# Attention scores as four products of 32 columns instead of one of 128

**Trace summary.** One profiled execution on the slowest core, in us unless ns is written; L12 is line 12 of the kernel. 1 busy time (PEld: TensorE's weight loads), 2 busy tenths in 40 slices (PEclk: granted clock), 3 DMA queues, 4 the chain that ended last, 5 costly groups with the idle time before them and its releaser, 6 DMA issues.

```text
span 192.7 us, 4878 instructions; the slowest of 8 cores (190.7 to 192.7 us)
## 1 busy us (share of the span) xinstructions
PE 175.5 (91%) x1744; PEld 103.0 (53%) x1744; DVE 145.0 (75%) x315; ACT 119.9 (62%) x256; POOL 76.6 (40%) x157
## 2 busy tenths in 40 slices
PE   6879999899899999999999998999999979878960
PEld 6854756755455544444454464455576534356950
DVE  0458999699999999999989988999950150338563
ACT  3244630601379888789699857999865576943412
POOL 3375840226143856773431314335130274223053
PEclk9999999999999999999999999999999996999997
DMA  5983736796331600000000000000000001100003
GB/s 130 240 266 92 222 115 133 165 248 171 97 90 51 153 8 3 1 4 3 4 1 3 4 0 0 4 0 6 5 0 1 3 2 54 54 3 0 2 0 109
DMA packets 12030, 11.79 MB, mean 61 GB/s; under 512 B 1285, under 2 KB 11494, under 8 KB 12006
## 3 DMA queue, kind: packets, MB, share of 16 engines
q1 hardware_dynamic: 12006, 11.48, 22.6%
HBM read 7.09 MB, written 4.19 MB: 59 GB/s over the span
## 4 chain that ended last, share of the span: by engine, by line
PE 61%; DVE 22%; POOL 5%; issue 4%; ACT 2%; DMA 2%; POOLq 0%; SPq 0%; DVEq 0%; ACTq 0%
DVE mx L909 17%; PE bank L1376 15%; PE bank L1159 12%; PE bank L1286 8%; PE bank L1151 7%; PE bank L1309 6%; PE bank L1419 3%; DMA x_sb<-in_x 2%; PE bank L1385 2%; POOL rdev L654 2%; DVE stats L799 2%; POOL z L771 2%; PE bank L1294 2%; PE bank L1397 1%; PE bank L1410 1%
## 5 line engine op out<-in xcount | busy, mean ns | idle before, releaser
L1072 ACT ACTIVATE probs<-bank 128x512 f32<-128x512 f32 (+2 forms) x160 | 79.5, 555 | 26.1 <-PE bank L1309 25.1
L909 DVE TENSOR_REDUCE mx<-bank 128x1 f32<-128x512 f32 (+3 forms) x160 | 89.6, 626 | 4.0 <-PE bank L1294 2.2
L1286 PE MATMUL bank<-k_stack,q_stack 48*128 48x512 f16 (+3 forms) x192 | 48.6, 328 | 2.5 <-DVE mx L909 0.8
L1376 PE MATMUL bank<-probs,v_padded 128*32 128x256 f32 (+2 forms) x640 | 46.5, 372 | 2.0 <-POOL probs L733 0.8
L1309 PE MATMUL bank<-q_stack,k_stack 50*128 50x256 f16 (+3 forms) x288 | 46.7, 276 | 0.2 <-issue 0.2
L1286 PEld LDWEIGHTS bank<-k_stack,q_stack 48*128 48x128 f16 x192 | 15.7, 93 | 31.4 <-issue 15.7
L733 POOL TENSOR_SCALAR_AFFINE_SELECT probs<-probs 128x512 f32<-128x512 f32 x32 | 20.6, 644 | 28.4 <-ACT probs L1072 28.4
L1294 PE MATMUL bank<-mask 64*128 64x128 f16 (+1 forms) x192 | 22.8, 216 | 0.0
L1376 PEld LDWEIGHTS bank<-probs,v_padded 128*32 128x32 f32 x640 | 14.1, 108 | 14.3 <-issue 11.4
L1309 PEld LDWEIGHTS bank<-q_stack,k_stack 50*128 50x128 f16 x288 | 16.0, 94 | 6.2 <-issue 5.9
L1294 PEld LDWEIGHTS bank<-mask 64*128 64x128 f16 x192 | 15.1, 95 | 2.6
(11 more groups left out here) (123 smaller groups left out, 247.7 us busy)
## 6 DMA issues: line engine op xcount, KB each, us to landing
k_stack<-k_parts SPq DMA_DIRECT2D x16, 96.0 KB, 3.3
q_stack<-q_parts SPq DMA_DIRECT2D x16, 96.0 KB, 3.7
k_parts<-parts_k SPq DMA_DIRECT2D x4, 256.0 KB, 4.3
q_parts<-parts_q SPq DMA_DIRECT2D x4, 256.0 KB, 4.1
out<-zo SPq DMA_DIRECT2D x3, 256.0 KB, 2.2
x_sb<-in_x SPq DMA_DIRECT2D x2, 256.0 KB, 3.7
x_sb<-in_x SPq DMA_DIRECT2D x1, 512.0 KB, 7.8
cos_sb<-in_cos SPq DMA_DIRECT2D x2, 256.0 KB, 6.6
```

The lines of the kernel that those rows point to most:

```text
L909: dve.tensor_reduce(mx[:, n % 2, half, at:at + tiles * (number - 1) + 1:tiles], bank[:, 0:number * w].rearrange("p (h w) -> p h w", h=numb ...
L1072: act.activation(probs[:, U % RING, heads[0]:heads[-1] + 1:2, 0:w], banks[S2_BANKS[slot]][:, 0:w * len(heads)] .rearrange("p (h t) -> p h ...
L1286: ins = pe.matmul(banks[S1_BANKS[slot]][:, k * w:(k + 1) * w], q_st[base:base + STACK, pair, t * P:(t + 1) * P], k_st[base:base + STACK, p ...
L1376: ins = pe.matmul(banks[ACC][VW * h:VW * (h + 1), o + part * w:o + (part + 1) * w], v_pad[:, j, g * HG + h, :], probs[:, U % RING, h, part ...
```

**Old kernel.**

- time, median of 3 runs (us): 194.12 (193.83 to 194.99)
- profiled execution: span of the slowest core (us): 192.7 (cores: 190.7 to 192.7)
- TensorE matmul busy (us, instructions): 175.5 (91%), 1744
- TensorE weight load busy (us, instructions): 103.0 (53%), 1744
- VectorE busy (us): 145.0 (75%)
- ScalarE busy (us): 119.9 (62%)
- GpSimd busy (us): 76.6 (40%)
- share of the chain that ended last: TensorE 61%, VectorE 22%

**Task.**

```python
xn = layernorm(x) * gamma + beta
q, k, v = heads(xn @ Wq + bq), heads(xn @ Wk + bk), heads(xn @ Wv + bv)
q, k = rope(q), rope(k)
scores = einsum('bhid,bhjd->bhij', q, k) / sqrt(16)        # L = 1024, 16 heads
probs = softmax(scores with -1e9 above the diagonal)
x = layernorm(x + x + (probs @ v) @ Wo + bo)
xr, xk = mixes of x with the row before it
out = layernorm(x + x + sigmoid(xr @ W_r.T) * (relu(xk @ W_k.T)**2 @ W_v.T))
```

**Modification.** Every score product, mask product and clock-keeping product with 128 columns of weights is given as four, each with 32 columns of weights, that write the four groups of 32 partitions of the same bank. The moving operand of the four is the same. A mask product of a strip takes only the half of the mask in which the strip lies, so a diagonal tile has one round of four mask products instead of two products in turn. The model that fixes the order counts the mask at 128 columns a head instead of 192.

```diff
+STRIP = 32
+STRIPS = P // STRIP
...
-                    end = stream(i % 2, len(heads) * (w + diagonal * 192) / 2400 + 0.022)
+                    end = stream(i % 2, len(heads) * (w + diagonal * P) / 2400 + 0.022)
...
-                        return len(heads) + 2 * diagonal
+                        return len(heads) + diagonal
...
-                        ins = pe.matmul(banks[S1_BANKS[slot]][:, k * w:(k + 1) * w],
-                                        q_st[base:base + STACK, pair, t * P:(t + 1) * P],
-                                        k_st[base:base + STACK, pair, half * CH:half * CH + w],
-                                        start=(k == 0), stop=(not diagonal), skip_group_check=True)
+                        for c in range(STRIPS):
+                            at = t * P + c * STRIP
+                            ins = pe.matmul(banks[S1_BANKS[slot]][c * STRIP:(c + 1) * STRIP, k * w:(k + 1) * w],
+                                            q_st[base:base + STACK, pair, at:at + STRIP],
+                                            k_st[base:base + STACK, pair, half * CH:half * CH + w],
+                                            start=(k == 0), stop=(not diagonal), skip_group_check=True)
...
-                        j = k - number
-                        ins = pe.matmul(area[:, :, w - P + j * HALF:w], mask[base:base + HALF, 0, j, :],
-                                        mask[base:base + HALF, 1, j, j * HALF:].unsqueeze(1)
-                                        .to_broadcast([HALF, number, P - j * HALF]),
-                                        start=False, stop=(j == 1), skip_group_check=True)
+                        for c in range(STRIPS):
+                            j = c * STRIP // HALF
+                            ins = pe.matmul(area[c * STRIP:(c + 1) * STRIP, :, w - P + j * HALF:w],
+                                            mask[base:base + HALF, 0, j, c * STRIP:(c + 1) * STRIP],
+                                            mask[base:base + HALF, 1, j, j * HALF:].unsqueeze(1)
+                                            .to_broadcast([HALF, number, P - j * HALF]),
+                                            start=False, stop=True, skip_group_check=True)
...
-                    ins = pe.matmul(banks[S2_BANKS[slot]][:, k * w:(k + 1) * w],
-                                    k_st[base:base + STACK + SHIFT, pair, j * P:(j + 1) * P],
-                                    q_st[base:base + STACK + SHIFT, pair, t0 * P + o:t1 * P], start=True, stop=True)
+                    for c in range(STRIPS):
+                        at = j * P + c * STRIP
+                        ins = pe.matmul(banks[S2_BANKS[slot]][c * STRIP:(c + 1) * STRIP, k * w:(k + 1) * w],
+                                        k_st[base:base + STACK + SHIFT, pair, at:at + STRIP],
+                                        q_st[base:base + STACK + SHIFT, pair, t0 * P + o:t1 * P], start=True, stop=True)
```

More of the change, by code:

```diff
@@ L1322, in keep_awake @@
                     for base, bank in ((0, S2_BANKS[2]), (HALF, ACC)):
-                        ins = pe.matmul(banks[bank][:, :], q_st[base:base + STACK, 0, 0:P], k_st[base:base + STACK, 0, 0:CH],
-                                        start=True, stop=True, skip_group_check=True)
+                        for c in range(STRIPS):
+                            ins = pe.matmul(banks[bank][c * STRIP:(c + 1) * STRIP, :],
+                                            q_st[base:base + STACK, 0, c * STRIP:(c + 1) * STRIP],
+                                            k_st[base:base + STACK, 0, 0:CH], start=True, stop=True, skip_group_check=True)
                         if bank != ACC:
```

**After the run.** Change in run time: +2.7%.

The changed kernel takes 200.12 us (median; 199.31 to 203.46) against 194.18 us for the kernel before on the same chip: 1.027 times as long, with a 95% interval of 1.0216 to 1.0324. It is slower. The ratio compares fast executions alone; the one at 203.46 us was in a slower state of the chip and is left out.

A forecast was written before the change was run, and what follows sets the result against it. VectorE and TensorE were both taken as full between 60 and 100 us. About 194 us, plus 2 for added instructions, minus 1 for cheaper masks, gave 195.0 us, with a range of 190.8 to 201.5 us.

The forecast's parts named there:

- the price of the added instructions: TensorE, narrow scores and masks: 724 products become about 2,500, each with a weight load; put at 1 to 3 us.
- the far tail: TensorE's instruction stream cannot be supplied at twice its length; then 200 us and more.
- VectorE bounds the middle: 60 to 100 us: VectorE busy 39.67 of 40 us, row maxima unchanged, so a faster TensorE gains little.
- Masks side by side: Diagonal tiles: mask strips stream 128 columns together, saving 4,096 columns, 1.7 us; at most about 1 us reaches the end.
- The way to a faster kernel: Shorter drain (about 0.1 us) before turns to sums frees VectorE from 45 to 140 us: about 191 us; over 1% faster 0.22.

**Why the prediction was right about the side and wrong about the size.**

The likeliest time was 195.0 us, in a range of 190.8 to 201.5 us; 200.12 us was measured. The range held it, the likeliest time was 5.1 us too low, and the likeliest outcome, no change within 1% (0.40, against 0.38 for slower), did not come. That the range held the time is partly luck: nothing in the sum sized the supply of code, and about 1.9 us of the loss came from a cause that was not in it at all.

- **The main cause of the loss.** Strips double TensorE's instructions (3,548 products for 1,744), and its code, fetched in packets of 256 instructions, comes too late where products are dense: between 42 and 69 us TensorE stood for up to 1.98 us at the ends of blocks and went on 1.2 to 1.6 us after the next packet had ended. One round of the same work took 1.55 us with whole products in the same order, 1.64 us in strips on the one core where TensorE did not stop in it, and 2.13 to 2.96 us where it stopped for 0.41 to 1.23 us. With two strips of 64 columns (540 added products instead of 1,804) these waits were gone and the kernel took 1.0132 times the time before instead of 1.027; with each of these products halved, which restores the number of instructions, the waits and the loss came back (1.0421, part of which the waits do not explain).
- **The longest waits were not the costliest.** Those at 42 to 52 us cost little in the new order of the steps: with strips only ahead of the second pass (the one that makes the scores turned) they were there, and the kernel took 1.0132 times as long, against 1.0096 for the new order alone; VectorE, which needs the scores, was short of them in that order anyway. The shorter ones at 58 to 69 us cost about 1 us: on core 0 two rounds between 58 and 64 us took 1.0 us longer than with the order alone.
- **The second cause.** The changed line in the model of the engines orders the steps anew. With that line changed alone, and every product whole, the kernel took 1.0096 times as long; with all strips in the old order it took 1.0186 times as long. Multiplied, the two give 1.028, and 1.027 was measured.
- **Step that failed: the price of the added instructions.** I took 1 to 3 us of slower issue at narrow products, from the 5 ns between weight loads. Issue was not slower in a steady round: its 28 products took 0.56 us, 20 ns each, as its eight whole products had, and on core 0 a round of eight score products of 128 columns and four masks, the narrow kind, took 0.51 us in 40 strips and 0.50 us whole. The Trainium skill, "TensorEngine Tiling (Array Packing)", section "Instruction Overhead", counts about 60 cycles for each matmul, an estimated 25 ns at 2.4 GHz; the 20 ns here are less, and strips on different tiles overlap in the timeline. The price was instead the supply of code. I had named that only as the far tail ("200 us and more"); it belonged in the sum, because the page before shows the code that is fetched (14 packets of 16 KB) and doubling it was certain.
- **Step that was missing: the order.** The sum had no term for the changed model line, though the diff showed it. It cost about 1.9 us.
- **Step that held: VectorE bounds the middle.** From the 80th to the 140th row maximum both kernels take 43.0 us. Masks side by side were to save 1.7 us of columns, of which I let 1 us reach the end; none of it is seen.
- **The way to a faster kernel did not come.** I had seen it in a shorter drain, the time in which the last score products leave the array before TensorE turns to the sums. Rounds of the same work took 0.56 us to that turn in both.
- **What makes the slowest core slowest.** Waits for code of 0.9 to 2.0 us between 42 and 52 us were followed on three of the eight cores by a stretch at half the granted clock (1.2 GHz), 3.4 to 10.2 us long. These three ended at 196.2 to 197.6 us, the other five at 194.2 to 197.1 us. That the waits caused these stretches is not shown: three cores with waits of 1.0 to 1.4 us kept their clock, and such stretches came without a wait for code too, on one core with the new order alone and on three with two strips of 64 columns.

What stays open: strips ahead of the second pass alone cost 0.4% above the new order (the two intervals overlap) and later strips alone 0.9%, though the longest code waits lie in the early part and the later strips alone had stops of 0.4 to 0.8 us on three cores only. How much of the later strips' 0.9% is waits for code, and how much something else, was not separated.

**What to carry to other kernels.**

Count an engine's instructions as a load on its code supply: one packet of code for 256 instructions needs some time to be fetched (here 0.9 to 2.1 us, and 1.2 to 1.6 us more until the engine went on), and a dense stretch is where it comes late, the more so while data loads run. A wait put down to "issue" in the middle of a group of products, at counts that stand 256 apart on all cores, is the mark of it. And when a change also touches the numbers that a scheduling model works with, run the new order with the old instructions before the rest is explained. What a wait costs is read from a round of the same work with it and without it: the longest waits here stood where the next engine was short of work anyway.

**What the runs showed of the hardware that was not expected.**

- TensorE waited up to 1.98 us (2.51 us in the run with halved products) for a code packet that was still under way or had just landed. In the dense part between 40 and 70 us packets start 3.3 to 5.8 us apart.
- Four times the score products, in strips that overlap in the timeline, kept TensorE busy for about the same time: 49.6 and 46.0 us, after 48.6 and 46.7 us.
- The step from harmless to harmful is narrow: 540 more instructions ahead of the second pass left the time at 1.0029, while with 696 more (as strips, in the new order) TensorE stood at the ends of blocks for up to 1.98 us.
